# Moving the value splits and one low part per head from VectorE to GpSimd in a fused transformer layer

### What does this kernel compute?

```python
a1 = _attn(q, k1, v1, causal=True)     # latent keys and values
a2 = _attn(q, ks, vs, causal=False)    # 64 selected tokens
a3 = _attn(q, kw, vw, causal=True)     # "window" keys and values
g = gate[:, :, None, None, None]
out = g[:, 0] * a1 + g[:, 1] * a2 + g[:, 2] * a3
```

### What does the change do?

Five things change in the attention. The subtraction that splits the values moves from VectorE to GpSimd, for the window values (before the first head, and from behind unit 80 to ahead of unit 74) and for the latent values (from behind unit 43 to ahead of unit 22); ScalarE's rounding of the same values moves with it, from unit 77 to 72 and from unit 42 to 20. Of the 84 low parts of a head VectorE made 19 (units 77, 79, 81 and 83 among the last) and makes 18 (79, 81 and 82); GpSimd made 65 and makes 66. The three query projections of a head after the first stood at units 1, 4 and 6, and stand at 1, 5 and 9. The last step of the gated sum of the head before moves from unit 82 to unit 79. No operation is added or dropped.

```diff
@@ schedule() @@
         if h:
-            for t, i in zip(prep_tasks("q", h), (1, 4, 6)):
-                at.setdefault((h, i), []).append(t)
+            spread(h, prep_tasks("q", h), 1, 13)
...
-SPLIT_L, SPLIT_W = HU - 2, NU - 7
+SPLIT_L, SPLIT_W = 20, HU + 28
...
-LO_DVE = sorted([2, 9, 15, 22, 28, 35, 42, 48, 54, 60, 63, 77, 79, 81, 83] + [i for i in range(NU) if UNITS[i][0] == SELECT])
+LO_DVE = sorted([2, 9, 15, 22, 28, 35, 42, 48, 54, 60, 63, 79, 81, 82] + [i for i in range(NU) if UNITS[i][0] == SELECT])
...
@@ GpSimd @@
+            def split_low(h, b):
+                raw, up = vals[b][:, :, 2 * DV:3 * DV], vals[b][:, :, DV:2 * DV]
+                pool.wait_ge(s["v_up"], split_number(h, b))
+                nc.gpsimd.tensor_tensor(raw, raw.bitcast(F32), up.bitcast(F32), ALU.subtract).then_inc(s["v_low"], 1)
...
+            split_low(0, WINDOW)
             for h in range(H):
                 for i in range(NU):
+                    if i == SPLIT_L + 2:
+                        split_low(h, LATENT)
+                    if i == SPLIT_W + 2 and h + 1 < H:
+                        split_low(h + 1, WINDOW)
...
@@ VectorE @@
-        FINISH = {HU + 6: 0, NU - 16: 1, NU - 14: 2, NU - 11: 3, NU - 8: 4, NU - 2: 5}
+        FINISH = {HU + 6: 0, NU - 16: 1, NU - 14: 2, NU - 11: 3, NU - 8: 4, NU - 5: 5}
...
-            def split_low(h, b):
-                raw, up = vals[b][:, :, 2 * DV:3 * DV], vals[b][:, :, DV:2 * DV]
-                dve.wait_ge(s["v_up"], split_number(h, b))
-                nc.vector.tensor_tensor(raw, raw.bitcast(F32), up.bitcast(F32), ALU.subtract).then_inc(s["v_low"], 1)
...
-            split_low(0, WINDOW)
...
-                    if back(h, i, 1) and back(h, i, 1)[1] in LO_DVE:
-                        lower(dve, *back(h, i, 1))
+                    if i - 1 in LO_DVE:
+                        lower(dve, h, i - 1)
...
-                    if i == SPLIT_W + 3 and h + 1 < H:
-                        split_low(h + 1, WINDOW)
-                    if i == SPLIT_L + 1:
-                        split_low(h, LATENT)
-            if NU - 1 in LO_DVE:
-                lower(dve, H - 1, NU - 1)
+                if NU - 1 in LO_DVE:
+                    lower(dve, h, NU - 1)
```

### Where does the old version spend its time?

How to read it: one execution, slowest core, us unless ns; L and a number is a source line. 1 busy time by engine, 2 the same in 40 slices (tenths; PEclk the granted TensorE clock), 3 DMA queues, 4 the chain that set the end, 5 groups by cost and what they waited for, 6 DMA issues and landing times. The chain is left out here.

```text
span 2573.2 us, 37397 instructions
## 1 busy us (share of the span) xinstructions
PE 2211.4 (86%) x11394; PEld 1858.2 (72%) x11394; DVE 1868.5 (73%) x3784; ACT 1716.6 (67%) x3574; POOL 1701.6 (66%) x1480
## 2 busy tenths in 40 slices
PE   0177578999999999999999999999999993738885
PEld 0165347888888888888888888888888882738884
DVE  2646557788888788888888888888888863555553
ACT  3433306888887878878788787888888882126663
POOL 4145507768787787878778787776776772018884
PEclk9975568999999999999999999999999996659997
DMA  9856717245342434524244342332213204326776
GB/s 382 341 198 215 248 43 208 71 99 122 90 128 75 95 104 97 139 75 112 75 109 118 83 123 55 81 63 53 57 30 68 36 14 113 119 89 193 200 201 170
DMA packets 199860, 314.81 MB, mean 122 GB/s; under 512 B 95915, under 2 KB 130219, under 8 KB 186731
## 3 DMA queue, kind: packets, MB, share of 16 engines
q1 hardware_dynamic: 189947, 298.23, 40.9%
q0 software_dynamic: 9712, 14.18, 2.9%
HBM read 210.20 MB, written 101.75 MB: 121 GB/s over the span
## 5 line engine op out<-in xcount | busy, mean ns | idle before, releaser
L1420 POOL TENSOR_TENSOR p_lo<-prob,p_hi 128x512 fp32r<-128x512 f32 (+3 forms) x1040 | 1209.8, 1179 | 397.6 <-ACT p_hi L1495 368.9
L1493 ACT ACTIVATE prob<-ps_s 128x512 f32<-128x512 f32 (+4 forms) x1344 | 727.3, 541 | 312.3 <-DVE ps_s L1738 191.4
L1495 ACT ACTIVATE p_hi<-ps_s 128x512 fp32r<-128x512 f32 (+3 forms) x1344 | 726.4, 540 | 1.6
L1630 DVE TENSOR_REDUCE max_part<-ps_x 128x1 f32<-128x512 f32 x744 | 504.4, 686 | 53.9 <-PE ps_x L1542 44.6
L1420 DVE TENSOR_TENSOR p_lo<-prob,p_hi 128x512 fp32r<-128x512 f32 (+2 forms) x240 | 214.0, 892 | 65.3 <-ACT p_hi L1495 63.0
L1628 DVE CUSTOM_DVE_ANT_0 ps_x<-ps_x,before 128x128 f32<-128x128 f32 x496 | 243.1, 492 | 25.3 <-PE ps_x L1542 18.8
L1595 PE MATMUL ps_o<-p_hi,v_lat 128*128 128x512 f32 (+3 forms) x640 | 239.5, 374 | 1.0 <-POOL p_lo L1420 1.0
L1595 PE MATMUL ps_o<-p_hi,v_win 128*128 128x512 f32 (+3 forms) x640 | 236.6, 370 | 0.4 <-POOL p_lo L1420 0.4
L1597 PE MATMUL ps_o<-p_lo,v_win 128*128 128x512 f32 (+3 forms) x640 | 235.2, 367 | 0.0
L1597 PE MATMUL ps_o<-p_lo,v_lat 128*128 128x512 f32 (+3 forms) x640 | 234.4, 366 | 0.0
L1738 DVE TENSOR_TENSOR ps_s<-ps_s,mask_kq 128x128 f32<-128x128 f32 x512 | 152.5, 301 | 54.3 <-PE ps_s L1514 48.4
(11 more groups left out here) (433 smaller groups left out, 5773.8 us busy)
## 6 DMA issues: line engine op xcount, KB each, us to landing
raw<-in_experts_w_dram SPq DMA_DIRECT2D x23, 1536.0 KB
wbuf<-in_tok_weight_dram SPq DMA_DIRECT2D x16, 2000.0 KB, 16.9
head_first<-kw_scratch SPq DMA_DIRECT2D x72, 256.0 KB, 5.0
kw_scratch<-st_hi SPq DMA_DIRECT2D x48, 256.0 KB, 2.3
kw_scratch<-st_lo SPq DMA_DIRECT2D x48, 256.0 KB, 3.0
q_scratch<-st_hi SPq DMA_DIRECT2D x48, 256.0 KB, 4.9
q_scratch<-st_lo SPq DMA_DIRECT2D x48, 256.0 KB, 5.3
head_first<-q_scratch SPq DMA_DIRECT2D x48, 256.0 KB, 5.7
```

The costliest lines, as they stand in the source:

```text
L1420: ns.tensor_tensor(upper if low else p_lo[:, i % LSLOTS, c:CH], prob[low:P, i % NPROB, c:CH], upper.bitcast(F32), ALU.subtract).then_inc(s ...
L1493: nc.scalar.activation(prob[low:P, i % NPROB, c:CH], ps_s[i % 3][low:P, c:CH], ACT.Exp, scale=SCALE).then_inc(s["p_full"], 1)
L1495: nc.scalar.activation(p_hi[:, i % SLOTS, c:CH], ps_s[i % 3][:, c:CH], ACT.Exp, scale=SCALE).then_inc(s["p_up"], 1)
L1630: ins = nc.vector.tensor_reduce(mpart[:, q, c:c + 1], bank[:, 0:w], axis=AX.X, op=ALU.max)
```

### How long did it take before?

| | |
|---|---|
| median of 3 runs | 2572.92 us (2567.82 to 2575.2) |
| the profiled execution | 2575.2 us, span 2573.2 us |
| granted TensorE clock, mean over the span | 0.926 |
| busy: TensorE, weight loads | 2211.4 us (86%), 1858.2 us (72%) |
| busy: VectorE, ScalarE, GpSimd | 1868.5 us (73%), 1716.6 us (67%), 1701.6 us (66%) |

### What was expected?

TensorE was taken to bound the attention, with at most some 9 us of idle time to win. About 2 us won against under 2 us of GpSimd lateness summed to about zero, perhaps 1 us won: 2572 us, range 2564 to 2583.

### Faster or slower?

The kernel now needs 1.1% more time.

| | before | after |
|---|---|---|
| median | 2571.75 us (2567.82 to 2575.2) | 2600.6 us (2595.83 to 2602.79) |
| ratio | | 1.0114, 95% interval 1.01 to 1.0128 |
| the profiled execution | 2575.2 us, span 2573.2 us | 2601.53 us, span 2599.8 us |
| busy: VectorE, ScalarE, GpSimd | 1868.5, 1716.6, 1701.6 us | 1842.9, 1715.3, 1743.4 us |

The change costs 29 us, 1.1%. I had forecast 2572 us and no difference. VectorE lost 26 us of work and GpSimd gained 42 us.

What follows compares the result with a forecast made beforehand.

Steps and rivals of the forecast that it cites:

- TensorE sets the pace: In the attention TensorE is busy 99.32 to 99.85 of 100 us, so only its idle time, at most some 9 us, can be won.
- the buffers hold about that much, under 2 us in all: Ahead of unit 74 GpSimd runs about 1.4 us late; three prob buffers and the four-unit lag hold it, 0.1 us per head.
- On average it fits: GpSimd gets 63 us of new work, against 325.3 us it sat idle waiting for ScalarE's p_hi.
- The price of the split: Each split on GpSimd costs about 1.38 us, priced by its other subtraction of 512 columns, 44 us in all.
- The query projections: Their wider spacing, together with VectorE's shortened mask additions, wins 2 us.
- VectorE's relief: VectorE loses 22 us of splits and one low part per head, shortening mask additions ScalarE waited 166.2 us for; TensorE hardly notices.
- The strongest way to be slower: GpSimd's lateness passes through prob to ScalarE and score banks; TensorE loses 0.8 us at some 31 splits, 25 us; slower: 0.20.

### Why was the prediction wrong: GpSimd was already full where the work was added?

**The cause, outright.** (A head is 84 units, each a block of 128 keys by up to 512 queries. GpSimd and VectorE make the low part of each unit's exponentials, and TensorE multiplies the values with it four units later, the "value product".) The change put two things into the last 13 units of each head: the split of the window values (1.74 us on GpSimd) and the low part of unit 77. Up to unit 78 GpSimd had next to no idle time there to take them: it already ran 14 low parts in 18.13 us without a gap in one head with projection tasks, and five in 6.92 us in one without. Its low parts came late, the value products on TensorE and the exponentials on ScalarE waited for them, and the stretch took 2.0 us longer in each of eleven heads with projection tasks, 2.3 us in each of three without and 1.1 us in the first, 30 us in all. The kernel lost 29 us (2571.75 to 2600.6); what the rest of the change wins and loses nearly cancels. With both parts put back, and the rest of the change left in, the stretch cost 0.07 us less than before and the kernel took 2570.68 us, ratio 0.9991 to the kernel before (0.9982 to 1.0001).

**"TensorE sets the pace", right by the busy share and wrong as a bound.** The prediction read a busy TensorE of 99.3 to 99.9 of 100 us and took from it that only TensorE's work counts and that at most 9 us could be won. In head 5 (counted from 0), from unit 71 to the next head, the same 73 matmuls are seen before (first fence) and after (second). The columns are the stretch, its length, then busy us and counts of TensorE, weight loads, VectorE, ScalarE and GpSimd, then the granted clock:

```profile
1050.70:1066.50 15.80, 15.80 (x73) 12.69 (x72) 11.59 (x23) 13.17 (x30) 14.30 (x11) 1.00 0.03 7
```

```profile
1064.10:1081.90 17.80, 16.45 (x73) 12.47 (x72) 11.35 (x22) 13.46 (x30) 15.92 (x13) 1.00 0.14 40
```

TensorE reads 100% busy before. But the value products of units 74, 75 and 76 in that stretch started 0.05 us after GpSimd had ended their low parts: TensorE was waiting, and the modelled ends of the matmuls ahead covered it. The timeline of the kernel before has one of these, with an idle weight load and a matmul of 0.50 us, where one that did not wait is drawn 0.40 us long:

```profile
1058.32 0.19 PEld L1595 LDWEIGHTS ps_o<-p_hi,v_lat 128*128 128x128 f32 x1 [0.30 <-POOL p_lo L1420]
1058.32 0.50 PE L1595 MATMUL ps_o<-p_hi,v_lat 128*128 128x512 f32 x1
```

The signs were in the trace before: weight loads busy 83 of 100 us, value products 0.05 us behind their low parts, and in this head 14 low parts on GpSimd without a gap, 18.13 us long. The Trainium skill, in Perfetto Trace Analysis, section Identifying the Most-Contended Engine, warns that matmul busy time is no measure of how close TensorE is to its limit, and sends the reader to the weight loads' share. This case's traces agree: the matmuls read 15.80 of 15.80 us where the weight loads read 12.69, and GpSimd with 14.30 was the fullest of the other engines.

**The step that failed: "the buffers hold about that much, under 2 us in all".** The prediction saw GpSimd run five low parts back to back in 6.92 us where the split was to go, called it about 1.4 us late behind the split, and charged 0.1 us per head for that and for unit 77, because three prob buffers and the lag of four units would hold it. That lateness does not go away. Between units 72 and 76 in head 13 the distance from a finished low part to its value product had already shrunk from 1.69 to 0.40 us before the change; from unit 76 on there are no row-maximum products to slow TensorE, and GpSimd takes 1.29 to 1.74 us per low part of 512 columns while ScalarE makes a pair of exponentials in 1.1 us. After the change that distance is 0.05 us from unit 74 to unit 78. The lateness would have been absorbed only if idle time of GpSimd had followed, and none did until it was through with unit 80. The term measured 2.0 to 2.3 us per head and not 0.1.

**The average that hid it.** "On average it fits" rested on 325.3 us in which GpSimd waited for ScalarE. Almost none of that idle time lies between units 72 and 78. The load was even overstated: 63 us of new work were forecast, and GpSimd's busy time grew by 42 us. Its splits took 49 us, but the low parts took only 5 us more and not 19, since GpSimd took unit 77 (512 columns) and unit 83 (128) and gave up unit 82 (512). With the latent split alone on GpSimd ahead of unit 22 the kernel took 2569.31 us, 0.9984 of the kernel before (0.9975 to 0.9994): the same kind of work, put where there is idle time, cost nothing in sum. A head took 0.5 to 0.6 us longer up to unit 27 and 0.7 to 1.0 us less from there to unit 49.

**Two smaller causes, one loss.** Neither added part explains it alone. With the window split alone back on VectorE the kernel took 2584.81 us, and with VectorE alone making the low parts of units 77, 79, 81 and 83 again 2587.79 us. I had expected the split to be worth 25 of the 29 us in the first case; it gave 16. They share one full queue: each alone costs 0.6 to 0.95 us per head in the stretch, both 2.0 to 2.3, which is more than their sum, as if the first part used up what distance there was. In the first of these runs the split itself had grown dearer, 1.78 us on VectorE against 0.68 before.

**The price of the split.** The prediction took 1.38 us from GpSimd's other subtraction of 512 columns. The window split took 1.74 us (median 1735 ns) and the latent split 1.47 (1468 ns). Too low, but at 1.4 us the split would, I take it, still have run into the full queue; no run shows that.

**The query projections.** The prediction expected them to win, with VectorE's relief, 2 us. Alone in the kernel before, their wider spacing made it 2577.48 us, ratio 1.0027: 0.50 us lost in each of the eleven heads that have them, 0.00 in the three that don't. The latent split brought something in return: with it and the spread in, and the two harmful parts out, a head stood at +0.05 us in the eleven and at -0.35 us in the three. So 0.45 of the 0.50 us came back in the eleven. VectorE's relief of 26 us brought nothing that can be seen beyond that: ScalarE's wait for its mask additions fell from 166.2 to 145.9 us in the changed kernel, which was slower all the same, and stood at 165.2 us in the one with both parts back.

**The strongest way to be slower** was named with 0.8 us at each of 31 splits, 2598 us. The time is nearly the measured one, but that is luck in part. The first half of its path is right: ScalarE's waits for prob buffers grew from 35.6 to 79.4 us. The second half is not what the trace shows: TensorE waited for GpSimd's low parts at its value products (46.4 us at their weight loads, from 8.9), and no wait for a score bank is listed any more, where 18.3 us at weight loads were before. Nor is the sum right: the latent splits cost nothing, and 2.0 to 2.3 us at each window split, roughly half of it through the exchanged low parts, is what was lost. That way had a chance of 0.20.

**What stays open.** With unit 77, the change also exchanged unit 83 to GpSimd for unit 82 to VectorE. This was put back only together with unit 77, so how much of that part's loss is unit 77's alone is not shown. Head 0 took 120.2 us before and 125.6 after, of which 2.4 us arises by unit 10. That part does not come from the change, as far as the traces tell: with the query projections alone moved, which leaves head 0's order of instructions as it was, head 0 also took 2.7 us longer by unit 10. The part behind the attention took some 5 us less in the trace after than in the one before; no run was made on it, and the other kernels' traces lie between the two.

### What carries over to other kernels?

When work moves to an engine that is less busy on average, read that engine's timeline at the very place, and in each kind of iteration: behind a run of operations without a gap, what is added there comes out later, however much idle time the engine has elsewhere. Here some 3 us of added work per head cost 2.0 to 2.3 us. For a pipeline with lags, look at the distance from a producer's end to its consumer's start unit by unit; where it falls to nothing the producer sets the pace, even if the consumer reads 100% busy. Two small additions to the same full run cost more here together than the sum of each alone, so undo them together as well as apart before one is blamed.

### What did the hardware show that I had not expected?

A subtraction of 512 float32 columns from SBUF to SBUF came at more than one price on either engine, and the price went with what the other one was doing. The window split on VectorE took 0.68 to 0.69 us in all 16 cases of the kernel before. With the window split back on VectorE and unit 77 left on GpSimd it took 1.78 us in 14 of 15 cases, each inside a run of GpSimd's low parts:

```profile
1943.26 1.78 DVE L1729 TENSOR_TENSOR v_win<-v_win 128x512 fp32r<-128x512 f32 x1
```

What differs is who started first. Each of the 14 slow splits started 0.24 to 0.25 us after one of GpSimd's low parts had, and ended about 0.55 us after that one's end. In the kernel before no low part was running when a split started; in 15 of the 16 cases one started 0.36 to 0.60 us later, and the split kept its 0.68 us.

On GpSimd the low part of 512 columns took 1.29 us in some cases and 1.74 in others, and the window split 1.26 us at the least and 1.74 in the median. The order of starts tells the two apart here too. Of the 720 low parts of 512 columns that GpSimd made in the kernel before, 124 took over 1.32 us, and all 124 started while a VectorE operation on two SBUF tensors was running. Of the other 596, at 1.26 to 1.32 us, 74 did.

In the changed kernel the last addition of the gated sum, moved from unit 82 to unit 79, took 1.37 to 1.39 us in 14 of the 15 heads that have a next one, where it took 0.68 us before. The addition ahead of it became cheaper in heads 11 to 14. This one in head 13 had taken 1.31 us in the kernel before:

```profile
1955.14 0.95 DVE L1722 TENSOR_TENSOR raw_o<-raw_o 128x512 f32<-128x512 f32 x1
```

The Trainium skill, in GPSIMD Engine Reference, section Specifications, says that GpSimd shares its SBUF interfaces with VectorE and contends with VectorE instructions of two SBUF inputs. The rows agree with it, with 1.78 us against 0.68 and 1.74 against 1.29 as its size here; no run isolated it. The Trainium skill, in section Engine selection of the same reference, puts GpSimd at about half of VectorE's speed for two inputs, and 1.26 us against 0.68 agrees.
